# Which granule a chunk of a CIN kernel begins with: layer 0 first, or layer 1 first

**Profile.** The page is one execution under the profiler, slowest core; times in us unless marked ns, Lnnn a source line. Parts: engine busy times, 40 slices in busy tenths (PEclk is TensorE's granted clock), DMA queues, the critical chain, the costliest instruction groups (busy, mean ns, idle before and its releaser), DMA issues.

```text
span 508.8 us, 6043 instructions
## 1 busy us (share of the span) xinstructions
PE 499.6 (98%) x1982; PEld 362.2 (71%) x1982; DVE 477.1 (94%) x440; ACT 395.8 (78%) x477; POOL 480.0 (94%) x167
## 2 busy tenths in 40 slices
PE   8999999999999999999999999999999999999996
PEld 6456777777777777777777777777777777777774
DVE  3889999999999999999999999999999999999882
ACT  0768887969778797887969788796987879788861
POOL 0698999999999999999999999999999999999992
PEclk9999999999999999999999999999999999999998
DMA  8998898798898978898788889879889898897600
GB/s 307 416 378 324 339 339 318 277 324 319 288 354 287 325 303 302 331 323 334 287 323 290 300 336 346 310 264 321 325 289 351 304 316 303 310 329 289 232 15 22
DMA packets 23646, 153.32 MB, mean 301 GB/s; under 512 B 2688, under 2 KB 4864, under 8 KB 7488
## 3 DMA queue, kind: packets, MB, share of 16 engines
q1 hardware_dynamic: 23616, 152.94, 81.7%
HBM read 152.67 MB, written 0.26 MB: 301 GB/s over the span
## 4 chain that ended last, share of the span: by engine, by line
PE 89%; DMA 6%; ACT 1%; POOL 1%; SPq 1%; DVE 1%; issue 0%; DVEq 0%; ACTq 0%
PE acc L289 20%; PE acc L306 18%; PE acc L294 18%; PE acc L295 17%; PE acc L300 4%; PE acc L299 4%; PE acc L302 4%; DMA xo<-in_x_other 3%; PE u L343 3%; DMA xn<-in_x_near 2%; POOL lo L586 1%; PE acc L368 1%; ACT hi L596 1%; DVE prod L410 0%; SPq L228 0%
## 5 line engine op out<-in xcount | busy, mean ns | idle before, releaser
L586 POOL TENSOR_TENSOR lo<-prod,hi 128x1536 fp32r<-128x1536 f32 (+2 forms) x158 | 474.0, 3114 | 3.2 <-ACT hi L596 3.2
L596 ACT ACTIVATE hi<-prod 128x1536 fp32r<-128x1536 f32 (+2 forms) x158 | 205.8, 1303 | 37.8 <-DVE prod L410 36.7
L294 PE MATMUL acc<-hi,w_hi 128*128 128x512 f32 x407 | 211.5, 520 | 0.0
L410 DVE TENSOR_TENSOR prod<-xo,h 128x1536 f32<-128x1536 f32 (+1 forms) x96 | 186.1, 1938 | 2.0 <-PE acc L306 0.9
L295 PE MATMUL acc<-hi,w_lo 128*128 128x512 f32 x407 | 159.7, 392 | 0.0
L306 PE MATMUL acc<-lo,w_hi 128*128 128x512 f32 x407 | 119.3, 392 | 2.0 <-POOL lo L586 2.0
L294 PEld LDWEIGHTS acc<-hi,w_hi 128*128 128x128 f32 x407 | 76.4, 188 | 42.9 <-issue 25.2
L295 PEld LDWEIGHTS acc<-hi,w_lo 128*128 128x128 f32 x407 | 76.6, 188 | 42.2 <-issue 30.5
L289 PE MATMUL acc<-prod,w1s 128*128 128x512 f32 x204 | 104.3, 596 | 0.8 <-POOL w_lo L580 0.5
L306 PEld LDWEIGHTS acc<-lo,w_hi 128*128 128x128 f32 x407 | 76.2, 188 | 20.1 <-POOL lo L586 3.3
L410 DVE TENSOR_TENSOR prod<-xn,shared 128x2048 f32<-128x2048 f32 x30 | 68.3, 2278 | 1.7 <-issue 1.7
(11 more groups left out here) (54 smaller groups left out, 323.6 us busy)
## 6 DMA issues: line engine op xcount, KB each, us to landing
xo<-in_x_other SPq DMA_DIRECT2D x96, 1024.0 KB, 5.2
xn<-in_x_near SPq DMA_DIRECT2D x30, 1280.0 KB, 5.5
xp<-in_x_pair SPq DMA_DIRECT2D x15, 384.0 KB, 8.0
xt<-in_x_cols SPq DMA_DIRECT2D x16, 128.0 KB, 7.8
xn<-in_x_near SPq DMA_DIRECT2D x2, 768.0 KB, 6.7
xn<-in_x_near SPq DMA_DIRECT2D x2, 512.0 KB, 7.2
w1s<-in_w SPq DMA_DIRECT2D x2, 512.0 KB, 11.2
w_small<-in_w SPq DMA_DIRECT2D x1, 547.5 KB, 5.5
```

Source lines behind the costliest of these rows:

```text
L294: pe.matmul(acc[:, :], w_hi[t], hi[j][:, t, :], start=False, stop=False)
L410: dve.tensor_tensor(prod[:, place(j), 0:whole, :], fields[:, 0:whole, :], by.unsqueeze(1).broadcast_to([P, whole, CHUNK]), ALU.mult).then_ ...
L586: pool.tensor_tensor(lo[j][:, some, :], prod[:, place(j), some, :], hi[j][:, some, :].bitcast(F32), ALU.subtract).then_inc(lo_ready, 1)
L596: act.activation(hi[j][:, some, :], prod[:, place(j), some, :], ACT.Copy).then_inc(hi_ready, 1)
```

**Old kernel.**

| what | value |
|---|---|
| time, median of 3 runs | 510.6 us (510.46 to 510.61) |
| profiled execution, its own time | 510.65 us |
| its span in the profile | 508.8 us |
| PE busy | 499.6 us, 98% |
| POOL busy | 480.0 us, 94% |
| DVE busy | 477.1 us, 94% |
| ACT busy | 395.8 us, 78% |
| share of PE in the chain that ended last | 89% |
| granted TensorE clock, mean | 0.997 |

**Reference program.**

```python
h = x
for i, (W, b) in enumerate(zip(Ws, bs)):          # 128, 128 and 1 outputs
    z = einsum('bhd,bmd,ohm->bod', h, x, W.reshape(O, H, F))
    z = relu(z + b[None, :, None])
    if i < n_layers - 1:
        h, direct = z[:, :O // 2], z[:, O // 2:]
    else:
        direct = z
    directs.append(direct)
return concatenate(directs, axis=1).sum(-1)       # 512 x 257
```

**Modification.** The order of granules becomes 1, 0, 2, 3, 4 for every chunk from 1 to the last but one, on all engines. On DVE the product of granule 0 moves behind that of granule 1. On ACT `make_hi(i, 0)` moves behind `make_hi_d(i, 1)`; in odd chunks `copy_pair` moves behind `make_hi(i, 0)`, next to `make_stack_hi`; and `copy_fields(3)` moves from chunk 1 to chunk 2, between `make_hi_d(2, 1)` and `make_hi(2, 0)`.

```diff
     def order(i):
-        return (1, 0, 2, 3, 4) if i == 1 else tuple(range(i == last, GRANULES))
+        if i == 0:
+            return tuple(range(GRANULES))
+        return (1, 0, 2, 3, 4) if i < last else (1, 2, 3, 4)
...
                 if i % 2:                                   # DVE
-                    if 1 < i < last:
-                        layer0(i)
                     layer1(i, 1)
                     layer1_d(i, 1)
+                    if i < last:
+                        layer0(i)
                     if i == 1:
-                        layer0(i)
...
                 else:
-                    if 0 < i < last:
-                        layer0(i)
                     layer1(i, 1)
                     layer1_d(i, 1)
+                    if i:
+                        layer0(i)
                     layer1(i, 2)
...
                     make_hi_d(i, 2)                         # ACT, i == 1
-                    if i + 2 <= last:
-                        copy_fields(i + 2)
                     make_hi(i, 3)
...
                 elif i % 2:
-                    if i > 1:
-                        leave1(i - 2)
-                    if 0 < i < last:
-                        make_hi(i, 0)
-                    if i < last:
-                        copy_pair((i + 1) // 2)
+                    leave1(i - 2)
                     make_hi(i, 1)
                     make_hi_d(i, 1)
                     if i < last:
+                        make_hi(i, 0)
+                        copy_pair((i + 1) // 2)
                         make_stack_hi((i + 1) // 2)
...
                     leave_direct0(i)
-                    if 0 < i < last:
-                        make_hi(i, 0)
                     make_hi(i, 1)
                     make_hi_d(i, 1)
+                    if i == 2:
+                        copy_fields(i + 1)
+                    make_hi(i, 0)
                     make_hi(i, 2)
```

More of the change, by code:

```diff
@@ L694, in _ @@
                     make_hi_d(i, 2)
-                    if i + 2 <= last:
-                        copy_fields(i + 2)
                     make_hi(i, 3)
                     make_hi_d(i, 3)
-                    if i < last:
-                        leave_hidden0(i + 1)
+                    leave_hidden0(i + 1)
                     make_hi(i, 4)
                 elif i % 2:
-                    if i > 1:
-                        leave1(i - 2)
-                    if 0 < i < last:
-                        make_hi(i, 0)
-                    if i < last:
-                        copy_pair((i + 1) // 2)
+                    leave1(i - 2)
                     make_hi(i, 1)
```

**Outcome.** New time over old: 1.0152, so slower.

The changed kernel takes 518.24 us (517.78 to 519.45, 4 runs) against 510.61 us: 1.0152 times as long, 95% interval 1.0134 to 1.0170, about 7.6 us slower. 512.6 us and at most 515.6 us were forecast: the direction was right, the size was not.

The account below looks back on a forecast made before the run. PE was taken to bound the steady part at 30.30 us a pair; 2.1 us of DVE stalls plus the opening's 0.3 us gave 513.0 us, lowered to 512.6 us for remaining lead, 8 times in 10 between 509.4 and 515.6.

Parts of the forecast that it names:

- PE sets the pace and DVE has hardly any slack: Steady part: PE takes 30.30 us a pair of chunks with no idle time, DVE 30.16 us, slack about 0.14 us.
- The copy behind the rounding stalls DVE: Odd chunks: `copy_pair` behind `make_hi(i, 0)` ends 2.0 us after product 0; DVE stalls some 0.3 us before the stack product.
- about 0.15 us a pair over 14 pairs is 2.1 us: Odd chunks: DVE's stall of some 0.3 us against 0.14 us of slack, summed to a loss of 2.1 us.
- PE's work and its switches stay the same, so nothing can be won there: Steady part: PE's work and number of switches are unchanged by the new order, so no gain there.
- DVE's lead no longer covers the loss, because PE now needs `lo_d` a granule earlier: Granule 1: DVE makes `lo_d` as late as before, PE needs it about 3 us earlier, so DVE's loss is uncovered.
- Some lead remains, so a little less: Whole run: some of DVE's lead remains, which lowers the estimate from 513.0 us to 512.6 us.
- The opening gives back its 1.3 us and 0.3 us more: Turn to chunk 2: moving `copy_fields(3)` ahead of DVE's second product loses the 1.3 us winnable there and some 0.3 us more.
- The other side, 509.5 us by a lead that covers the stalls: All chunks: DVE's lead covers its stalls, the opening keeps most of 1.3 us: 509.5 us; faster by over 0.2% given 0.26.

**Why the prediction was wrong.**

The main cause of the 7.6 us is the place of the copy of the pair in ACT's order, behind the rounding of granule 0 in the odd chunks. It makes DVE lose about 0.6 us in every pair of chunks, and DVE then sets the pace of the kernel. With that copy alone put ahead of the rounding the kernel took 513.49 us, 1.0053 times the time before in place of 1.0152: some 5 us of 7.6 came back. With the copy of the field for chunk 3 moved to the start of chunk 2 as well it took 511.16 us: another 2.3 us.

The trace divides the 7.2 us of span. Each part is counted between the last products of PE's granule 0, with 2.95 us for the granule 1 that the new order puts ahead (what it takes PE in chunk 15, 250.85 to 253.80):

| part | us |
|---|---|
| up to chunk 2 (56.28 against 52.71 + 2.95) | +0.6 |
| 14 pairs, chunks 2 to 30 (429.96 against 424.48) | +5.5 |
| chunk 30 to the end (29.76 against 28.66) | +1.1 |

Point by point:

- *PE sets the pace and DVE has hardly any slack* was right. DVE's own pair was put at 30.16 us, the mean over half the run, small waits included; with the 0.61 us taken off the 30.68 us after the change it is 30.07 us. The slack was 0.24 us and not 0.14.
- *The copy behind the rounding stalls DVE* was the right mechanism, and **its size is the step that failed**: "about 0.15 us a pair over 14 pairs is 2.1 us". The stall was put at 0.3 us; it is 0.61 us. In chunk 1, from which it was read, ACT started the copy 1.40 us behind the start of the rounding, in the steady part 1.51 us; and the DVE product in between starts 0.08 us before the one ahead of it ends and counts not its 1.75 us but 1.66 us. These three are 0.28 us of the missing 0.36 us; the rest is 0.02 to 0.04 us at single steps. 0.61 - 0.24 is 0.37 us, where the pairs measure 0.38 us: 14 of them make 5.3 us.
- *PE's work and its switches stay the same, so nothing can be won there* was right, but its pace did not stay the same. With both copies placed well PE waits no more for another engine in the steady part than it did, yet takes 30.41 us a pair in the new order, against 30.31: 1.4 us over 14 pairs. Why isn't shown. This lies under DVE's 30.68 us, so it doesn't add to the result; it is what stays behind when the pair's copy alone is put ahead: that gave back 3.8 of the 5.5 us between chunks 2 and 30 (426.12 against 429.96).
- *DVE's lead no longer covers the loss, because PE now needs `lo_d` a granule earlier* was right in that the loss was paid, and wrong in its reason: the order before did not cover such a loss either. With one more DVE operation of 0.60 us in the odd chunks the kernel before took 515.38 us, 5.0 us more, which is all of the excess over PE's pace. The lead was counted at `lo_d`; the tighter edge runs from DVE's stack product over ACT to the emptying of `acc0`, with 1.2 us.
- *Some lead remains, so a little less* had the wrong sign: the end measures 1.1 us more. 0.4 us of it is the store of the result, 3.26 us from its issue to the end of the span, against 2.82 us before and 2.62 to 2.95 us in the kernels with moved copies. In the rest PE waits for POOL (0.4 us at a weight load) and for DVE's sums (0.3 us). With the pair's copy put ahead the end took 28.64 us, as before, with a store of 2.62 us.
- *The opening gives back its 1.3 us and 0.3 us more* was right in kind and somewhat small: granule 0 of chunk 2 ends 0.6 us late. The place of the field's copy, priced at 1.6 us by these two terms, makes DVE wait 1.96 us and cost 2.3 us in time: with the pair's copy ahead in both kernels, 513.49 us fell to 511.16 us when the field's copy was moved too.
- *The other side, 509.5 us by a lead that covers the stalls*, did not come. Even with both copies moved to better places the kernel took 511.16 us, 1.0010 times the time before (0.9991 to 1.0029).

The Trainium skill, in Perfetto Trace Analysis, section Identifying the Most-Contended Engine, says that matmul busy time is no good measure of how close a kernel is to its limit, because matmuls are pipelined. The trace agrees: PE read 100.00 busy before and 99.96 after in the same 100 us, while its products fell from 404 to 398 and the weight loads from 73.74 to 72.37 us. The same section of the Trainium skill takes the engine with the highest occupancy for the one to work on, with other measures for TensorE. Here the measurement differs: DVE set the pace after the change, at 96.91 us busy of 100, below POOL at 98.47.

**What to carry to other kernels.**

Where engines' own paces lie within 1% of each other (here PE 30.31, POOL 30.25 and DVE 30.07 us a pair), price every wait that a reorder puts into any of them, with start-to-start times from the steady part, and take off only the slack between those paces. When a producer's order changes, move the small copies that another engine is about to wait for ahead of the long operation whose result is wanted later. Find a lead by its tightest edge, along every wait of the consumer, not by the first buffer that comes to mind.

**What the runs showed that was not expected.**

- A DVE operation starts some 0.08 us before the record of the one before it ends (1.74 us long, the next one 1.66 us behind its start); a wait costs this overlap too, so 0.52 us shown as idle were 0.61 us of pace.
- The same PE instructions in another order of granules took 30.41 against 30.31 us a pair, without a new wait. The excess stands in no single gap: from chunk 5 to chunk 29, start to start, the products of `hi`, `hi_d` and `lo` took 15.29, 2.77 and 6.00 us a pair with both copies moved, against 15.22, 2.75 and 5.97 us before.
